# Attention block on one core: q and k as two float32r parts instead of three bf16 parts, and score matmuls as 64-row tiles in alternate array halves

## The chip, the cores and the metric

The kernel runs on one core of one Trainium2 chip. The metric is the device time of one execution in microseconds (us); lower is better.

## The reference, cut to what matters

x is (4, 1024, 128) in float32: 4096 tokens in four batches, 16 heads of 8 numbers each. The weights of the feed-forward part are 352 wide and quantised in blocks of 16.

```python
h = _layernorm(x, axis=-1) * (1 + ca) + sa
q = _split_heads(x @ Wq.T, b, s)              # of h; 16 heads of 8
k = _split_heads(x @ Wk.T + bk, b, s)
v = _split_heads(x @ Wv.T, b, s)
scores = jnp.einsum('bhqd,bhkd->bhqk', q, k) * scale
attn = jax.nn.softmax(scores, axis=-1)
out = jnp.einsum('bhqk,bhkd->bhqd', attn, v)
x = x + ga * (out.transpose(0, 2, 1, 3).reshape(b, s, DIM) @ Wo.T + bo)
h = _layernorm(x, axis=-1) * (1 + cb) + sb
h = silu(fp4_linear(h, w_gate)) * fp4_linear(h, w_up)
x = x + gb * fp4_linear(h, w_down)
```

## The kernel before, in words

**Work and tiles.** The order of each engine's work is written out by hand, with semaphores between the engines. The work is cut into 32 steps: `i = 4 * c + g`, where c is one of eight chunks of 512 query tokens and g is one of four groups of four heads. Each step goes over eight tiles of 128 keys (`kt`), and each of these over the four heads of the group (`r`). I call one `kt` a key tile and one `i` a step. Chunks 2 to 4 and 5 to 6 are hardware loops, the others are written out; `kind` is the code's name for the variant of a chunk.

**What one key tile does.** For each head, `scores` (L596) multiplies the keys with the queries into one of two PSUM banks `st`, and ScalarE's exp (L826) reads it into `prob`. Between these matmuls, `mx` (L552) computes the scores of a later step once more, in the other layout, into one of three PSUM banks `mx`, and VectorE's `mx_read` (L1087) reduces each 128x512 to 128 maxima. After the eight matmuls comes `weighted` (L609), the product of the probabilities and v of the key tile before it: four float32 matmuls of 512 columns, one in each strip of 32 array columns, into `o_ps`. Between the second and third head `others` puts the small matmuls: transposes (L509), the output projection (L684), the feed-forward part (L666, L700, L724), and the projections of q, k and v (L540 to L542) of a token tile twelve ahead. Their results are read by ScalarE's `side` and VectorE's `side`; GpSimd does most of the elementwise arithmetic of the feed-forward part.

**Three parts.** float32 q and k are written as the sum of three bf16 parts: `p_hi` rounds, GpSimd's `p_rest` (L930) subtracts, `p_mid` rounds, GpSimd's `p_lo` (L934) subtracts. A head's 8 numbers thus give 3 x 3 x 8 = 72 product rows. The parts go to DRAM (`write_parts`, L412 to L419; q is written three times over), and `load_step` (L421 to L429) reads them back with heads along the free dimension: `kop` has 72 rows of k parts in three DMAs, `qop` 72 rows of q parts in one, `vop` the values in one. Rows 96 and 97 of `qop` hold the negated maximum of each query in two parts, against ones in `kop`, so that the score matmul subtracts the maximum: it reads 98 rows, the maximum matmul 96. Rows 72 to 95 are zeros against ones.

**What sets the order around the change.** Semaphores: `scores` waits for the exp of two matmuls before (L595), and its first one of a step for the two rows of maxima (`s_sh`); `mx` waits for the reduce of three before. The rows of maxima come from a chain: the last maxima of the step, `m_row` on VectorE, a transpose `m_turn` and ScalarE's `m_neg` in key tile 5, `m_hi` and `m_lo` (L1102, L1106) on VectorE in key tile 6, and then two DMAs `write_shift` (L435) on SyncE's queue. SyncE issues every DMA, in order: in a step an input tile, the residual tile, `load_step` two steps ahead, every second step `write_parts`, the output tile, `write_shift`.

**The beginning.** Twelve token tiles are projected first. When the first eight are in DRAM, `load_step` of steps 0 and 1 runs, and PE and VectorE do 44 maxima matmuls and reduces (`MLEAD`) before the first scores.

Of the kernel before, what the change touches and what calls it, by code (L numbers as in the profile page):

```python
# [5 lines left out]
F32 = mybir.dt.float32  # L6
BF16 = mybir.dt.bfloat16
# [20 lines left out]
PARTS = 3  # L28
ROWS = PARTS * PARTS * HD
SHIFT = 96  # L30
SROWS = SHIFT + 2
MLEAD = 11
# [3 lines left out]
WRITES = 16 * 5  # L36
# [5 lines left out]
ONES = 0x3F803F80  # L42
# [70 lines left out]
def adaln_block(nc, x_d, wq_d, wk_d, bk_d, wv_d, wo_d, bo_d, wg_d, wu_d, wd_d, c_d, wmod_d, out_d):  # L113
# [17 lines left out]
    kparts_d = nc.dram_tensor("kparts", [PARTS, P, T], BF16, kind="Internal").ap()  # L131
    qparts_d = nc.dram_tensor("qparts", [PARTS, PARTS, P, T], BF16, kind="Internal").ap()
    vones_d = nc.dram_tensor("vones", [T, NH * VW], F32, kind="Internal").ap()

    with ExitStack() as ctx:
# [49 lines left out]
        qkr = sb("qkr", [P, SLOTS, 2, P])  # L185
# [10 lines left out]
        shift = sb("shift", [NR * QT, 2, P], BF16)  # L196
# [23 lines left out]
        xq2 = sb("xq2", [P, P])  # L220
# [16 lines left out]
        hq2 = sb("hq2", [P, FF])  # L237
# [33 lines left out]
        s_phi, s_pr, s_pmid, s_plo = sem("p_hi"), sem("p_rest"), sem("p_mid"), sem("p_lo")  # L271
# [59 lines left out]

        def own(t, slot):

            return t if isinstance(t, int) and t < PLEAD else slot
# [9 lines left out]
        def x_rounded(eng, tt, parity, n):  # L344
# [4 lines left out]
            tt(xq2[:, :], xq1[:, :], amg[:, :], ALU.subtract).then_inc(s_xq2, 1)  # L349
# [3 lines left out]
            tt(xq[:, :].rearrange("p (b k) -> p b k", k=16), xq2[:, :].rearrange("p (b k) -> p b k", k=16),  # L353
# [17 lines left out]
        def h_rounded(eng, tt, parity, n):  # L371
# [3 lines left out]
            tt(hq2[:, :], hq1[:, :], hmg[:, :], ALU.subtract).then_inc(s_hq2, 1)  # L375
# [3 lines left out]
            tt(hq[:, :].rearrange("p (b k) -> p b k", k=16), hq2[:, :].rearrange("p (b k) -> p b k", k=16),  # L379
# [4 lines left out]
        def _(sp):  # L384
# [21 lines left out]
            def write_parts(first, n, t, col, written):  # L406
# [7 lines left out]
                k, q = (parts[:, m, :, slots].rearrange("p s n t -> p s (n t)") for m in (1, 0))  # L414
# [6 lines left out]
            def load_step(slot, g, batch_col, chunk_col):  # L421

                rows = kparts_d.rearrange("s (d h) t -> (s d) h t", h=NH)[:, NR * g:NR * g + NR, :]
                for n in range(PARTS):
                    sp.dma_start(kop[24 * n:24 * n + 24, slot], rows[:, :, bass.ds(batch_col, S)]).then_inc(s_kq[slot], 16)
                rows = qparts_d.rearrange("s n (d h) t -> (s n d) h t", h=NH)[:, NR * g:NR * g + NR, :]
                sp.dma_start(qop[0:ROWS, slot], rows[:, :, bass.ds(chunk_col, CH)]).then_inc(s_kq[slot], 16)
                v = vones_d[bass.ds(batch_col, S), NR * VW * g:NR * VW * (g + 1)].rearrange("(k p) w -> p k w", p=P)
                sp.dma_start(vop[:, slot], v).then_inc(s_kq[slot], 16)  # L429

            def write_shift(slot, j):

                sp.wait_ge(s_mlo, value(j + 1))
                for n in range(2):
                    sp.dma_start(qop[SHIFT + n:SHIFT + n + 1, slot].rearrange("p r (q t) -> p (r q) t", t=P), shift[:, n, :])\  # L435
                        .then_inc(s_sh[slot], 16)
# [70 lines left out]
        def _(pe):  # L507
# [70 lines left out]
            for hg in range(MLEAD):  # L578
                if hg % KT == 0:

                    pe.wait_ge(s_kq[hg // KT], 80)
# [45 lines left out]
            def chunk(c, kind):  # L627
                for g in range(NG if kind < 8 else 7):
                    i = 4 * c + g
                    for kt in range(KT):  # L630
# [119 lines left out]
        def _(act):  # L750
# [37 lines left out]
            def p_mid(t, par):  # L788
                act.wait_ge(s_pr, value(t + 1))
                put(parts[:, :, 1, own(t, par)], qkr[:, par]).then_inc(s_pmid, 1)  # L790

# [59 lines left out]
            def side(c, kind, g, kt, i):  # L851
                if kt == 0 and has_p(kind) and not (kind == 0 and g == 0):
                    p_mid(i + PLEAD - 1, (g + 3) % 4)
# [51 lines left out]
            for _ in segments(act, chunk):  # L905
                p_mid(NT - 1, SLOTS - 1)
# [3 lines left out]
        def _(pool):  # L910
# [8 lines left out]
            for slot in (2, 3):  # L919
                nc.gpsimd.memset(kop[:, slot].bitcast(U32), ONES).then_inc(s_const, 1)  # L920
# [6 lines left out]
            def p_rest(t, par):  # L927

                pool.wait_ge(s_phi, value(t + 1))
                tt(qkr[:, par], qk[:, par], parts[:, :, 0, own(t, par)], ALU.subtract).then_inc(s_pr, 1)  # L930

            def p_lo(t, par):
                pool.wait_ge(s_pmid, value(t + 1))
                tt(parts[:, :, 2, own(t, par)], qkr[:, par], parts[:, :, 1, own(t, par)], ALU.subtract).then_inc(s_plo, 1)  # L934

            p_rstd(0, 0)
            for t in range(PLEAD + 3):
# [405 lines left out]
```

## Time and profile before

| | |
|---|---|
| median of 3 runs | 1010.2 us (1007.6 to 1010.28) |
| span of the profiled execution | 1007.2 us |
| PE busy | 927.1 us (92%) |
| VectorE (DVE) busy | 845.5 us (84%) |
| ScalarE (ACT) busy | 700.6 us (70%) |
| GpSimd (POOL) busy | 366.9 us (36%) |
| moved by DMA | 56.8 MB, 56 GB/s |

The profile page gives no time of its own for the profiled execution beside its span; the span is 0.4 us under the fastest of the three runs, 3.0 us under their median. PE is the record of matmuls, PEld that of weight loads, which overlap with them. Matmul records overlap one another too: the start of one to the start of the next is what it costs, and its own length is longer. A float32 matmul leaves two records, so the 1024 float32 matmuls of L609 show as 2048. PEclk is the granted clock, 1.00 for 2.4 GHz and 0.50 for 1.2 GHz.

### The profile page before, as it was taken

Reading aid. Unit: us, or ns where it says so; the run is one execution under the profiler, and the core shown is the slowest. Engines: PE = TensorE matmul, PEld = TensorE weight load, DVE = VectorE, ACT = ScalarE, POOL = GpSimd, SP = SyncE. Lnnn points to the kernel's source line nnn. Section 1 sums busy time; section 2 is a strip of 40 time slices with the busy share of each in tenths; the row PEclk is TensorE's granted clock in tenths of the full one; section 3 lists DMA queues with packets and bytes.
Section 4 is the critical chain, followed back from the end, with each engine's and each line's share of the span. In section 5 each row is a group of like instructions: output and inputs, shape, how many; then the busy total and the mean of one; then the engine's idle time right before and its main releaser. Section 6 shows DMA issues by size and latency. Waiting matters only on the chain.

```text
span 1007.2 us, 20124 instructions
## 1 busy us (share of the span) xinstructions
PE 927.1 (92%) x5050; PEld 339.0 (34%) x5050; DVE 845.5 (84%) x1938; ACT 700.6 (70%) x1566; POOL 366.9 (36%) x629
## 2 busy tenths in 40 slices
PE   5399999999999998999979999999999999999854
PEld 3212222333333333333323333333333333333332
DVE  7899998889888887888868888788989899894375
ACT  4206777777887886777758777677777777778622
POOL 5500000124444443344434444333433344444442
PEclk9759999999999999899979999999999999999856
DMA  2822232323232322123232220322222222200000
GB/s 81 217 89 45 45 82 45 85 48 85 50 88 49 88 51 51 44 46 86 50 85 50 62 68 10 85 48 49 48 47 44 47 47 48 48 7 6 11 14 9
DMA packets 97860, 56.80 MB, mean 56 GB/s; under 512 B 39844, under 2 KB 88424, under 8 KB 97768
## 3 DMA queue, kind: packets, MB, share of 16 engines
q1 hardware_dynamic: 97768, 55.81, 23.8%
q8 instruction: 28, 0.46, 0.2%
q14 instruction: 64, 0.52, 0.2%
HBM read 38.49 MB, written 17.04 MB: 55 GB/s over the span
## 4 chain that ended last, share of the span: by engine, by line
PE 74%; DVE 10%; ACT 7%; issue 5%; DMA 1%; POOL 1%; SPq 1%; ACTq 1%; DVEq 0%; POOLq 0%
PE st L596 23%; PE o_ps L609 22%; PE mx L552 18%; ACT prob L826 5%; DVE mpart L1087 4%; PE a_ps L509 2%; PE b_ps L666 2%; PE b_ps L700 2%; PE b_ps L724 1%; PE b_ps L509 1%; PE a_ps L684 1%; DMA vop<-vones 1%; ACT sg L752 0%; SPq L417 0%; PE mx L532 0%
## 5 line engine op out<-in xcount | busy, mean ns | idle before, releaser
L1087 DVE TENSOR_REDUCE mpart<-mx 128x1 f32<-128x512 f32 x1024 | 668.3, 679 | 102.8 <-PE mx L552 90.4
L826 ACT ACTIVATE prob<-st 128x512 f32<-128x512 f32 x1024 | 556.0, 596 | 187.0 <-PE st L596 177.9
L552 PE MATMUL mx<-kop,qop 96*128 96x512 bf16 x1024 | 402.1, 394 | 22.0 <-DMA vop<-vones 13.1
L596 PE MATMUL st<-qop,kop 98*128 98x512 bf16 x1024 | 395.7, 388 | 13.8 <-ACT prob L826 6.5
L609 PE MATMUL o_ps<-prob,vop 128*9 128x512 f32 x2048 | 271.1, 602 | 0.2 <-ACT osb L752 0.2
L596 PEld LDWEIGHTS st<-qop,kop 98*128 98x128 bf16 x1024 | 98.9, 97 | 374.2 <-ACT prob L826 311.4
L552 PEld LDWEIGHTS mx<-kop,qop 96*128 96x128 bf16 x1024 | 100.9, 99 | 93.9 <-DVE mpart L1087 38.8
L609 PEld LDWEIGHTS o_ps<-prob,vop 128*9 128x9 f32 x2048 | 30.7, 88 | 101.7 <-issue 86.2
L976 POOL TENSOR_TENSOR yg<-y,gate_tab 128x128 f32<-128x128 f32 x32 | 14.8, 463 | 132.4 <-ACT y L752 132.2
L996 POOL TENSOR_TENSOR ars<-ave,negpow 128x1 f32<-128x1 f32 x32 | 18.2, 569 | 94.3 <-DVE ave L1269 94.3
L925 POOL TENSOR_TENSOR prs<-pve,negpow 128x1 f32<-128x1 f32 x32 | 18.1, 566 | 78.1 <-DVE pve L1075 78.1
L930 POOL TENSOR_TENSOR qkr<-qk,parts 128x256 f32<-128x256 f32 x32 | 21.4, 668 | 64.7 <-ACT parts L752 63.9
L347 POOL TENSOR_TENSOR xq<-xq,amg 128x128 f32<-128x128 f32 x27 | 12.2, 453 | 65.5 <-DVE amg L1287 65.5
L752 ACT ACTIVATE mneg<-a_ps 16x128 f32<-16x128 f32 x32 | 8.2, 255 | 36.7 <-PE a_ps L509 36.7
L359 POOL TENSOR_TENSOR tg<-sg,gate 128x352 f32<-128x352 f32 x27 | 25.2, 934 | 23.2 <-ACT sg L752 23.0
L1004 POOL TENSOR_TENSOR ah<-axn,cb_tab 128x128 f32<-128x128 f32 x32 | 15.1, 472 | 45.0 <-DVE axn L1272 45.0
L364 POOL TENSOR_TENSOR hh<-tg,up 128x352 f32<-128x352 f32 x27 | 25.0, 927 | 15.2 <-ACT up L752 15.1
L341 POOL TENSOR_TENSOR xq<-h,ainv 128x128 f32<-128x128 f32 x27 | 10.9, 402 | 45.6 <-DVE ainv L1302 45.6
L373 POOL TENSOR_TENSOR hq<-hq,hmg 128x352 f32<-128x352 f32 x26 | 24.3, 933 | 2.9 <-DVE hmg L1287 2.9
L375 POOL TENSOR_TENSOR hq<-hq,hmg 128x352 f32<-128x352 f32 x26 | 24.4, 937 | 2.0
L934 POOL TENSOR_TENSOR parts<-qkr,parts 128x256 bf16<-128x256 f32 x32 | 21.8, 682 | 8.7 <-ACT parts L752 8.5
L992 POOL TENSOR_TENSOR a<-a,gate_tab 128x128 f32<-128x128 f32 x32 | 14.6, 456 | 27.9 <-ACT a L752 27.9
(169 smaller groups left out, 968.0 us busy)
## 6 DMA issues: line engine op xcount, KB each, us to landing
kop<-kparts SPq DMA_DIRECT2D x96, 192.0 KB
qop<-qparts SPq DMA_DIRECT2D x32, 288.0 KB
qparts<-parts SPq DMA_DIRECT2D x36, 192.0 KB, 2.7
vop<-vones SPq DMA_DIRECT2D x32, 144.0 KB
qparts<-parts SPq DMA_DIRECT2D x6, 384.0 KB, 4.8
kparts<-parts SPq DMA_DIRECT2D x12, 192.0 KB, 2.7
xres<-in_L_attn_x SPq DMA_DIRECT2D x32, 64.0 KB, 1.8
out<-res SPq DMA_DIRECT2D x32, 64.0 KB, 1.6
```

The lines of the kernel that those rows point to most:

```text
L359: tt(tg[:, :], sg[:, :], gc[:, :], ALU.mult).then_inc(s_tg, 1)
L364: tt(hh[:, :], tg[:, :], uc[:, :], ALU.mult).then_inc(s_hh, 1)
L373: tt(hq1[:, :], hq0[:, :], hmg[:, :], ALU.add).then_inc(s_hq1, 1)
L375: tt(hq2[:, :], hq1[:, :], hmg[:, :], ALU.subtract).then_inc(s_hq2, 1)
L509: return nc.tensor.transpose(out, in_, ident[0:rows, 0:rows])
L552: nc.tensor.matmul(mx_ps[u % 3][:, :], qop[0:SHIFT, slot, head, q * P:(q + 1) * P], kop[0:SHIFT, slot, head, half * 512:(half + 1) * 512], ...
L596: nc.tensor.matmul(st_ps[n % 2 if isinstance(n, int) else r % 2][:, :], kop[0:SROWS, g, r, kt * P:(kt + 1) * P], qop[0:SROWS, g, r, :], st ...
L609: last = nc.tensor.matmul(o_ps[32 * r:32 * r + VW, :], vop[:, slot, k, r * VW:(r + 1) * VW], prob[:, k % 2, r, :], start=(k == 0), stop=(k ...
L826: nc.scalar.activation(prob[:, kt % 2, r, :], st_ps[r % 2][:, :], ACT.Exp, scale=SCALE)\
L930: tt(qkr[:, par], qk[:, par], parts[:, :, 0, own(t, par)], ALU.subtract).then_inc(s_pr, 1)
L934: tt(parts[:, :, 2, own(t, par)], qkr[:, par], parts[:, :, 1, own(t, par)], ALU.subtract).then_inc(s_plo, 1)
L1087: v.tensor_reduce(mpart[:, par, u // 2, u % 2:u % 2 + 1], mx_ps[u % 3][:, :], AX_X, ALU.max).then_inc(s_mxr, 1)
```

## The change

q and k are kept as two parts of type float32r. `p_mid` and `p_rest` are gone: `p_hi` rounds and one GpSimd subtraction gives the other part. A head has 2 x 2 x 8 = 32 product rows, row 32 is a zero against a one, and rows 33 and 34 hold the maximum's two parts: the maximum matmul reads 33 rows and the score matmul 35. Two heads of a group stand in partitions 0 to 34, the other two in 64 to 98. `scores` takes its first two heads from the lower half and `mx` beside them from the upper, then the other way round. `write_parts` has three DMAs in place of five, `load_step` thirteen in place of five, `write_shift` four in place of two. Two scratch tiles go (`xq2`, `hq2`); their steps write in place.

```diff
-PARTS = 3
+PARTS = 2
 ROWS = PARTS * PARTS * HD
-SHIFT = 96
+MROWS = ROWS + 1
+SHIFT = MROWS
 SROWS = SHIFT + 2
+HALF = 64
-WRITES = 16 * 5
+WRITES = 16 * 3
+LOADS = 16 * 13
...
-        parts = sb("parts", [P, 2, PARTS, PLEAD, P], BF16)
+        parts = sb("parts", [P, 2, PARTS, PLEAD, P], F32R)
-        kop = sb("kop", [P, NG, NR, S], BF16)
-        qop = sb("qop", [P, NG, NR, CH], BF16)
+        kop = sb("kop", [P, NG, NR // 2, S], F32R)
+        qop = sb("qop", [P, NG, NR // 2, CH], F32R)
...
+        def mx_of(hg, r):
+
+            return (2 if r < 2 else 0) + hg // QT, hg % QT
...
-                for m in range(PARTS):
-                    sp.dma_start(qparts_d[:, m, :, cols].rearrange("s p t -> p s t"), q).then_inc(written, 16)
+                sp.dma_start(qparts_d[:, :, cols].rearrange("s p t -> p s t"), q).then_inc(written, 16)
...
-                for n in range(PARTS):
-                    sp.dma_start(kop[24 * n:24 * n + 24, slot], rows[:, :, bass.ds(batch_col, S)]).then_inc(s_kq[slot], 16)
...
+                for half in range(2):
...
+                    for n in range(PARTS):
+                        at = half * HALF + n * PARTS * HD
+                        for again in range(PARTS):
+                            sp.dma_start(kop[at + again * HD:at + (again + 1) * HD, slot].bitcast(F32), k_rows[n]).then_inc(s_kq[slot], 16)
+                        sp.dma_start(qop[at:at + PARTS * HD, slot].bitcast(F32), q_rows).then_inc(s_kq[slot], 16)
...
-                head, q, half = u // 8, u // 2 % QT, u % 2
+                (head, q), half = mx_of(hg, r), r % 2
+                base = head // 2 * HALF
...
-                nc.tensor.matmul(mx_ps[u % 3][:, :], qop[0:SHIFT, slot, head, q * P:(q + 1) * P],
-                                 kop[0:SHIFT, slot, head, half * 512:(half + 1) * 512], start=True, stop=True).then_inc(s_mx, 1)
+                nc.tensor.matmul(mx_ps[u % 3][:, :], qop[base:base + MROWS, slot, head % 2, q * P:(q + 1) * P],
+                                 kop[base:base + MROWS, slot, head % 2, half * 512:(half + 1) * 512], start=True, stop=True).then_inc(s_mx, 1)
...
-                nc.tensor.matmul(st_ps[n % 2 if isinstance(n, int) else r % 2][:, :], kop[0:SROWS, g, r, kt * P:(kt + 1) * P],
-                                 qop[0:SROWS, g, r, :], start=True, stop=True).then_inc(s_st, 1)
+                nc.tensor.matmul(st_ps[n % 2 if isinstance(n, int) else r % 2][:, :], kop[base:base + SROWS, g, r % 2, kt * P:(kt + 1) * P],
+                                 qop[base:base + SROWS, g, r % 2, :], start=True, stop=True).then_inc(s_st, 1)
```

PE's own order stays as it was; the change moves instructions on SyncE's queue and on GpSimd. On SyncE's queue, in step 0 and at the start of step 1, this stood before (L435 is `write_shift`, L404 an input tile, L425 to L429 `load_step`):

```order
L435 DMA qop<-shift 1x16x128 x2
L404 DMA xin<-in_L_attn_x 128x128
L425 DMA kop<-kparts 24x4x1024 x3
L427 DMA qop<-qparts 72x4x512
L429 DMA vop<-vones 128x8x36
L435 DMA qop<-shift 1x16x128 x2
```

At the same place of the changed kernel, from the last two of the four k and q groups of one `load_step` on (L432 to L435 are `load_step`, L443 is `write_shift`, L407 the input tile):

```order
L432 DMA kop<-kparts 8x2x1024 x2
L433 DMA qop<-qparts 16x2x512
L432 DMA kop<-kparts 8x2x1024 x2
L433 DMA qop<-qparts 16x2x512
L435 DMA vop<-vones 128x8x36
L443 DMA qop<-shift 1x8x128 x4
L407 DMA xin<-in_L_attn_x 128x128
```

The order of the pieces is the same, but a step's loads are thirteen issues and its rows of maxima four.

On GpSimd, in the beginning, while the first token tiles are split, before (L925 is `p_rstd`, L930 `p_rest`, L934 `p_lo`):

```order
L930 TENSOR_TENSOR qkr<-qk,parts 128x256
L925 TENSOR_TENSOR prs<-pve,negpow 128x1
L930 TENSOR_TENSOR qkr<-qk,parts 128x256
L934 TENSOR_TENSOR parts<-qkr,parts 128x2x128
L925 TENSOR_TENSOR prs<-pve,negpow 128x1
L930 TENSOR_TENSOR qkr<-qk,parts 128x256
```

And at the same place of the changed kernel (L929 is `p_rstd`, L934 the one subtraction, `p_lo`):

```order
L934 TENSOR_TENSOR parts<-qk,parts 128x2x128
L929 TENSOR_TENSOR prs<-pve,negpow 128x1
L934 TENSOR_TENSOR parts<-qk,parts 128x2x128
L929 TENSOR_TENSOR prs<-pve,negpow 128x1
L934 TENSOR_TENSOR parts<-qk,parts 128x2x128
```

A token tile has two GpSimd instructions in place of three.

## Rows read from the trace of the kernel before

**Rows 1.** The page's head, engines' busy time, and the chain that ended last

```profile
span 1007.2 us, 20124 instructions
PE 927.1 (92%) x5050; PEld 339.0 (34%) x5050; DVE 845.5 (84%) x1938; ACT 700.6 (70%) x1566; POOL 366.9 (36%) x629
...
PE 74%; DVE 10%; ACT 7%; issue 5%; DMA 1%; POOL 1%; SPq 1%; ACTq 1%; DVEq 0%; POOLq 0%
```

**Rows 2.** The costliest groups: busy us, mean ns of one, idle before, releaser

```profile
L1087 DVE TENSOR_REDUCE mpart<-mx 128x1 f32<-128x512 f32 x1024 | 668.3, 679 | 102.8 <-PE mx L552 90.4
L826 ACT ACTIVATE prob<-st 128x512 f32<-128x512 f32 x1024 | 556.0, 596 | 187.0 <-PE st L596 177.9
L552 PE MATMUL mx<-kop,qop 96*128 96x512 bf16 x1024 | 402.1, 394 | 22.0 <-DMA vop<-vones 13.1
L596 PE MATMUL st<-qop,kop 98*128 98x512 bf16 x1024 | 395.7, 388 | 13.8 <-ACT prob L826 6.5
```

**Rows 3.** Windows: us, busy PE PEld DVE ACT POOL, PEclk, DMA, GB/s

```profile
40.00:76.00 36.00, 25.50 (x45) 4.55 (x45) 33.91 (x57) 0.27 (x1) 0.00 (x0) 0.50 0.44 110
...
107.00:133.00 26.00, 25.59 (x142) 7.22 (x140) 24.91 (x46) 19.19 (x42) 1.89 (x3) 1.00 0.24 51
...
544.65:571.64 26.99, 26.82 (x161) 10.26 (x164) 23.82 (x58) 21.61 (x50) 12.35 (x21) 1.00 0.21 46
780.00:806.00 26.00, 25.77 (x149) 9.10 (x147) 23.24 (x53) 19.77 (x44) 10.23 (x18) 1.00 0.21 45
...
916.80:944.00 27.20, 24.38 (x133) 7.39 (x132) 4.42 (x20) 23.59 (x51) 12.29 (x21) 1.00 0.03 8
```

**Rows 4.** Timeline of PE, second half of one key tile: start, length

```profile
552.77 0.60 PE L509 MATMUL a_ps<-ident,osb 128*128 128x128 f32 x4
553.21 0.38 PE L596 MATMUL st<-qop,kop 98*128 98x512 bf16 x1
...
553.87 0.38 PE L552 MATMUL mx<-kop,qop 96*128 96x512 bf16 x1
554.18 1.04 PE L609 MATMUL o_ps<-prob,vop 128*9 128x512 f32 x8
555.16 0.39 PE L596 MATMUL st<-qop,kop 98*128 98x512 bf16 x1
```

**Rows 5.** Timeline of PE in the last step, which has no maxima matmuls

```profile
918.24 1.05 PE L609 MATMUL o_ps<-prob,vop 128*9 128x512 f32 x8
...
941.42 1.04 PE L609 MATMUL o_ps<-prob,vop 128*9 128x512 f32 x8
```

**Rows 6.** Timeline of DVE in one step; brackets: idle before

```profile
546.21 0.69 DVE L1087 TENSOR_REDUCE mpart<-mx 128x1 f32<-128x512 f32 x1 [0.66 <-PE mx L552]
546.82 0.28 DVE L1291 TENSOR_REDUCE amax<-h 128x8 f32<-128x128 f32 x1
```

**Rows 7.** SyncE's issues, L435's landing, PE's next step (timelines, source), SyncE's longest wait

```profile
568.55 1.15 SPq L435 DMA_DIRECT2D qop<-shift  x2
...
571.58 1.16 SPq L425 DMA_DIRECT2D kop<-kparts  x3
...
DMA to landing us min/median/max: 1.6/1.7/3.1
...
572.55 0.39 PE L596 MATMUL st<-qop,kop 98*128 98x512 bf16 x1
...
SPq L435 <- DVE shift L1106: 342.4, 32, 21.5
```

**Rows 8.** The beginning: GpSimd's timeline, one of SyncE's issues (chain), PE's first maxima

```profile
24.18 0.67 POOL L934 TENSOR_TENSOR parts<-qkr,parts 128x256 bf16<-128x256 f32 x1
...
26.00 0.67 POOL L934 TENSOR_TENSOR parts<-qkr,parts 128x256 bf16<-128x256 f32 x1
...
36.78 0.65 SPq L417
...
48.53 18.72 PE L552 MATMUL mx<-kop,qop 96*128 96x512 bf16 x32 [13.14 <-DMA vop<-vones]
```

More of the change, by code:

```diff
@@ L6 @@
 F32 = mybir.dt.float32
-BF16 = mybir.dt.bfloat16
+F32R = mybir.dt.float32r
 U32 = mybir.dt.uint32
@@ L195, in adaln_block @@
         mneg = sb("mneg", [NR * QT, P])
-        shift = sb("shift", [NR * QT, 2, P], BF16)
+        shift = sb("shift", [NR * QT, 2, P], F32R)
         osb = sb("osb", [P, CH])
@@ L270, in adaln_block @@
         s_pT, s_pxm, s_pqkv, s_pqk = sem("p_turned"), sem("p_mod"), sem("p_qkv"), sem("p_qkv_out")
-        s_phi, s_pr, s_pmid, s_plo = sem("p_hi"), sem("p_rest"), sem("p_mid"), sem("p_lo")
+        s_phi, s_plo = sem("p_hi"), sem("p_lo")
         s_pwr = [sem(f"p_written{n}") for n in range(SLOTS // 2)]
@@ L434, in write_shift @@
                 for n in range(2):
-                    sp.dma_start(qop[SHIFT + n:SHIFT + n + 1, slot].rearrange("p r (q t) -> p (r q) t", t=P), shift[:, n, :])\
-                        .then_inc(s_sh[slot], 16)
+                    for half in range(2):
+                        at, rows = half * HALF + SHIFT + n, slice(half * NR * QT // 2, (half + 1) * NR * QT // 2)
+                        sp.dma_start(qop[at:at + 1, slot].bitcast(F32).rearrange("p r (q t) -> p (r q) t", t=P), shift[rows, n, :].bitcast(F32))\
+                            .then_inc(s_sh[slot], 16)
             sp.wait_ge(s_ffz, 1)
@@ L905, in _ @@
             for _ in segments(act, chunk):
-                p_mid(NT - 1, SLOTS - 1)
+                pass
         @block.gpsimd
@@ L925, in p_rstd, with p_lo @@
                 tt(prs[:, par, :], pve[:, par, :], negpow[:, :], ALU.pow).then_inc(s_prs, 1)
-            def p_rest(t, par):
+            def p_lo(t, par):
                 pool.wait_ge(s_phi, value(t + 1))
[L930 to L934, printed above, removed]
+                tt(parts[:, :, 1, own(t, par)], qk[:, par], parts[:, :, 0, own(t, par)].bitcast(F32), ALU.subtract).then_inc(s_plo, 1)
             p_rstd(0, 0)
-            for t in range(PLEAD + 3):
+            for t in range(PLEAD + 2):
                 if t + 1 < PLEAD:
                     p_rstd(t + 1, (t + 1) % SLOTS)
-                if 1 < t < PLEAD + 2:
-                    p_rest(t - 2, (t - 2) % SLOTS)
-                if t > 2:
-                    p_lo(t - 3, (t - 3) % SLOTS)
+                if t > 1:
+                    p_lo(t - 2, (t - 2) % SLOTS)
             pool.wait_ge(s_tab, TABS)
@@ L1025, in _ @@
             v.memset(o_ps[:, :], 0.0).then_inc(s_const, 1)
-            v.memset(kop[64:P, 0].bitcast(U32), ONES).then_inc(s_const, 1)
-            v.memset(kop[64:P, 1].bitcast(U32), ONES).then_inc(s_const, 1)
+            for slot in range(2):
+                v.memset(kop[:, slot].bitcast(F32), 1.0).then_inc(s_const, 1)
             dve.wait_ge(s_cth, 1)
@@ L1086, in mx_read @@
                 dve.wait_ge(s_mx, value(32 * j + u + 1))
[L1087 removed]
+                head, q = mx_of(hg, r)
+                v.tensor_reduce(mpart[:, par, head * QT + q, r % 2:r % 2 + 1], mx_ps[u % 3][:, :], AX_X, ALU.max).then_inc(s_mxr, 1)
             def m_row(j, par):
@@ L1105, in m_lo @@
                 dve.wait_ge(s_mhi, value(j + 1))
-                v.tensor_tensor(shift[:, 1, :], mneg[:, :], shift[:, 0, :], ALU.subtract).then_inc(s_mlo, 1)
+                v.tensor_tensor(shift[:, 1, :], mneg[:, :], shift[:, 0, :].bitcast(F32), ALU.subtract).then_inc(s_mlo, 1)
             def p_hi(t, slot):
@@ L1110, in p_hi @@
                 v.tensor_copy(parts[:, :, 0, t], qk[:, slot]).then_inc(s_phi, 1)
-            def p_mid(t, slot):
-                dve.wait_ge(s_pr, t + 1)
-                v.tensor_copy(parts[:, :, 1, t], qkr[:, slot]).then_inc(s_pmid, 1)
-            for t in range(PLEAD + 4):
+            for t in range(PLEAD + 3):
                 if t < PLEAD:
@@ L1125, in _ @@
                     p_hi(t - 3, (t - 3) % SLOTS)
-                if t >= 4:
-                    p_mid(t - 4, (t - 4) % SLOTS)
                 if t < NG:
-                    v.memset(qop[64:P, t].bitcast(U32), 0).then_inc(s_const, 1)
+                    v.memset(qop[:, t].bitcast(U32), 0).then_inc(s_const, 1)
             def ff_quant(step):
```

43 lines of the change are left out of this document (16 added, 27 removed).

## The prediction

> **What bounds the kernel now.** I read the page's head first, then the chain that ended last. PE is busy for 927 of 1007 us, and 74% of the chain lies on it; VectorE follows with 10%, although it is busy for 845 us [rows 1]. The groups show where the two meet. VectorE's reduces take 668 us, and of the 103 us that it idles before them 90 end when a maxima matmul ends. ScalarE idles 178 us before its exps for a score matmul [rows 2]. Both wait for PE, so PE bounds.
>
> Then the windows, a step each. In a step with projections and feed-forward work (27.0 us) PE has 26.8 us, VectorE 23.8, ScalarE 21.6. In a step after the projections have ended (26.0 us) PE has 25.8, VectorE 23.2. In steps 0 to 3, where VectorE also quantises the weights, VectorE is busy for 24.9 of 26.0 us beside a PE of 25.6 [rows 3]. So there is a second bound close behind the first, and in the first four steps it is already there.
>
> PE's timeline says what a key tile costs. Score and maxima matmuls follow at a pitch of 0.22 us (from 553.21 to 553.87 are three of them). From the last to `weighted` it is 0.31, and `weighted` takes 0.98 until the next score matmul; four transposes of `others` add 0.44 [rows 4]. A key tile without others is thus 8 x 0.22 + 0.09 + 0.98 = 2.83 us of PE. `weighted` also shows that matmuls in different parts of the array run side by side: eight records of 512 columns end in 1.04 us.
>
> **PE after the change.** Every score matmul stands beside a maxima matmul of the other half. If both halves stream together, and one float32r matmul takes the time of one bf16 matmul, four pitches of 0.22 go in each key tile: 0.88 us, 7.0 us a step. Neither has a row. A float32r matmul lies between the bf16 matmul's 0.22 and a float32 matmul, of which four side by side take 0.98, so that one streams for about that time. I take 0.22: a float32 matmul leaves two records, one for each piece of its weights, while a part that is rounded already is one piece. The overlap lies between none and whole; I take whole, because the strips of `weighted` overlap so. In a sentence of its own: the Trainium skill, "FP8 and Floating Point Precision", TensorE Precision Notes, gives true FP32 four passes and has a reduced precision that truncates what is read, which would be one pass; no run here shows it.
>
> What is then left on PE has a direct witness. Step 31 has scores, `weighted` and others, but no maxima matmuls at all, which is what the whole overlap would make of every step. Its eight key tiles take 941.42 - 918.24 = 23.2 us [rows 5], held by the ping-pong with ScalarE over two banks. So PE and ScalarE together allow 23.2 us a step, 3.8 less than now.
>
> The clock stays in that step: PEclk is 1.00 with this very pattern [rows 3]. So I cost the clock at nothing.
>
> Switches between kinds of tiles are new: `others` use the whole array, and stand now between 64-row tiles. The one switch that the trace has, into `weighted`, costs 0.31 - 0.22 = 0.09 us [rows 4]. Seven of eight key tiles have others, so 14 switches make 1.3 us a step on PE. In my forecast they lie beside VectorE's work, since with 0.44 us of others the third score still waits for the first exp. In sentences of their own: the Trainium skill, "TensorEngine Tiling (Array Packing)", Key Properties, says that changing the tiling mode drains TensorE. Taken as the whole drain, a record less its streaming (0.38 - 0.22 = 0.16), it would make a switch dearer; in the four key tiles with the longest others about 0.5 us a step would come through, and 26 such steps would make the sum below 970 in place of 957. The row of 0.09 speaks for the cheap one.
>
> **VectorE becomes the bound.** Its records of a step make 23.8 us. A reduce with a wait behind it shows 0.69, but the next instruction can start 0.61 after [rows 6]; with some 6 waits a step (200 in all) the need is about 23.3 us, and 22.7 without projections. Its work is hardly changed. It does not run gapless: the best stretch, step 1, has 24.9 of 26.0, or 96%, so I take 23.3 / 0.96 = 24.3 and 22.7 / 0.96 = 23.6.
>
> **The rows of maxima.** This is what is late next. `write_shift` was two issues in 1.15 us, and each lands 1.7 us after it is issued. PE needed them at 572.55, 4.0 us after 568.55 [rows 7]; two issues need 0.6 + 1.7 = 2.3. Four need 3 x 0.58 + 1.7 = 3.4. When VectorE bounds, PE waits for reduces and follows right behind: from `m_lo` to the first scores of the next step are two reduces (1.2), a matmul and `weighted` (1.3), about 2.5 us. So PE stalls for 0.9 us. Behind that wait stand the scores and maxima of the next step. VectorE has three banks of reduces left when it begins and runs dry only for the end: I take 0.6 us a step (bounds 0 and 0.9). That gives 24.9 and 24.2 us.
>
> **The loads.** Thirteen issues of 0.39 are 5.0 us of SyncE where five were 1.9. They are needed in key tile 5 of the following step, some 17 us later, and SyncE waits 342 us in 32 waits for `m_lo` alone, 10.7 a step [rows 7]: hidden. Without this slack they would cost 3.1 a step.
>
> **The splitting.** ScalarE loses one instruction a tile and GpSimd one. Both idle beside PE, and both stay less busy than VectorE; nothing.
>
> **The beginning.** One token tile passes every 1.82 us, with GpSimd's three instructions filling the time [rows 8]; two of them fill 1.25. VectorE loses `p_mid` too. I take 0.4 us for each of the eight tiles that the loads wait for, 3.2. Three groups of writes save two issues of 0.65 each, 3.9, of which I count the last two groups, 2.6. Eight more load issues before the first maxima cost 3.1. From 48.53 on VectorE's reduces set the pace, at 18.72 / 32 = 0.59 us and PEclk 0.50 [rows 3, 8]: unchanged. The first `write_shift` adds 1.2, with nothing to hide it. Sum: -1.5 (bounds -8 and +4).
>
> **The sum.** Steps 4 to 19: 16 x (27.0 - 24.9) = 33.6. Steps 20 to 29: 10 x (26.0 - 24.2) = 18. Steps 0 to 3: VectorE is full already, and the later rows of maxima take what little PE gives; nothing. Steps 30 and 31, the end and the gaps at the loops' edges: nothing, since the maxima matmuls are few there. Beginning 1.5. Together 53 us. The profiled span becomes 1007.2 - 53 = 954; the span of now stands 3.0 under the median of 1010.2. Against the median I forecast 1010.2 - 53 = 957 us. The case's own bounds: without any loss beside VectorE's 23.3 and 22.7, and 8 from the beginning, 1010 - 59 - 33 - 8 = 910; with dear switches and 0.5 us more of coupling a step (three engines near 24 us with two and three banks between them), 957 + 13 + 13 + 5.5 = 989.
>
> **The rivals.** *The halves don't overlap* (or float32r streams twice as long and they do; the sum is the same). PE keeps its 27.0 us a step, and the switches are no longer hidden: 26 steps x 1.3 = 34 us more, less 1.5 from the beginning: about 1043 us, slower. It decides at the point where a pair costs more than about 0.40 us instead of 0.44 now: (0.44 - 0.40) x 4 x 8 is just the 1.3. For it: no row has two row tiles at once. Against it: the strips overlap almost wholly. 12%.
>
> *float32r is streamed as float32.* Four pairs of 0.87 a key tile in place of 1.76: 1.7 us x 8 x 30 = 410, about 1420 us. For it: both are read as four bytes. Against it: the second record of float32. 4%.
>
> *The coupling eats half.* PE's queue is in order; a stall of the maxima's rows stops scores and maxima together, and ScalarE with 21.6 us of work has only two banks. If steps come to 26 and 25.1, 1010 - 16 - 9 = 985, and 998 with the dear switches on top. For it: ScalarE is at 80% now and would be at 88. Against it: step 31 at 23.2 and step 1 at 96%. 12%.
>
> *PE falls to the slow clock* more often, because it waits more. At 1.2 GHz a pair is 0.43 and `weighted` near 1.9, about 4.4 us a key tile with others. Each 10% of the time there costs some 30 us. Against it: step 31. 2%.
>
> **How the numbers follow.** Forecast 70%, coupling 12%, the three slow ones 18% together, of which the clock could also end level. A measurement of this kernel can tell 0.3%, 3 us. Faster by more: 0.81; within: 0.03; slower: 0.16. The range reaches down to 924: the forecast without the stall for the rows of maxima (26 x 0.6 = 16), with half of VectorE's gaps (13) and a better beginning (4); below it, down to 910, every loss would have to be gone, for which I leave 3%. It reaches up to 1000, the end of the coupling case. Outside are the slow cases and that remainder, 21% in all.
>
> **What would show it.** Right: PE busy well below VectorE; the chain that ended last mostly on VectorE's reduces; score and maxima records starting within some 0.02 us of each other; VectorE at 95% or more in steps 4 to 29, steps of 24.9 and 24.2 us; a wait of PE for qop<-shift near 0.9 us in most steps; PEclk 1.00 there. Wrong: a pair that still takes 0.44 us, two records for each float32r matmul, or VectorE's idle time for PE as long as before.

## The result, and the profile after

The changed kernel takes 1156.4 us (median of 4 runs, 1120.4 to 1186.6) against 1008.9 us (1005.8 to 1010.3) for the kernel before on the same chip; the ratio is 1.118, interval 1.109 to 1.127. Ratios, here and below, compare the runs that lie within 1.5% of the fastest of their kernel. The changed kernel is slower by 12%, where 957 us was forecast. Its runs spread by 6% because the clock that PE was granted differs from run to run, from 0.744 to 0.809 of full speed; the kernel before has 0.940 to 0.954 in all of its runs. The profiled execution is the run of 1120.4 us, with a span of 1118.6 us and a clock of 0.809 (before: 0.943).

The page's head and the chain of the changed kernel, against [rows 1]:

```profile
span 1118.6 us, 20544 instructions
...
PE 1012.7 (91%) x5050; PEld 402.1 (36%) x5050; DVE 847.6 (76%) x1926; ACT 699.8 (63%) x1546; POOL 350.2 (31%) x597
...
PEclk9655975579999998999799998998789955655565
...
PE 70%; ACT 8%; DVE 8%; issue 5%; DMA 4%; SPq 3%; POOL 1%; ACTq 1%; DVEq 0%; POOLq 0%
```

PE is still the bound, and more so: it is busy for 1013 us, 86 more than before, although its matmuls now run in pairs. The third line shows what has changed beside it. It is the granted clock in 40 slices of 28 us, and 5 is the slow clock: ten slices have it, in the beginning, around 170 to 220 us and in the end. The page of the kernel before has it in two, one at each end.

The costliest groups, against [rows 2]:

```profile
L1084 DVE TENSOR_REDUCE mpart<-mx 128x1 f32<-128x512 f32 x1024 | 672.4, 679 | 183.3 <-PE mx L561 175.4
L832 ACT ACTIVATE prob<-st 128x512 f32<-128x512 f32 x1024 | 555.6, 596 | 300.2 <-PE st L606 290.1
```

VectorE and ScalarE do the same work in the same time, and wait longer for PE: VectorE 175 us where it waited 90, ScalarE 290 where it waited 178.

Windows of the changed kernel (us, busy PE PEld DVE ACT POOL, PEclk, DMA share, GB/s), two where the clock is whole and the others around its first falls and in the last steps, against [rows 3]:

```profile
145.00:150.00 5.00, 4.55 (x31) 1.37 (x30) 4.84 (x12) 3.63 (x7) 0.55 (x1) 1.00 0.64 155
150.00:155.00 5.00, 4.55 (x20) 1.38 (x20) 3.94 (x7) 2.20 (x5) 0.00 (x0) 0.76 0.00 2
155.00:200.00 45.00, 43.70 (x168) 14.83 (x168) 28.44 (x50) 23.20 (x49) 1.28 (x2) 0.50 0.15 23
...
572.56:599.42 26.86, 26.28 (x160) 11.08 (x156) 24.09 (x58) 21.37 (x49) 11.85 (x20) 1.00 0.27 43
...
1020.00:1040.00 20.00, 20.00 (x63) 7.51 (x56) 1.14 (x4) 9.44 (x20) 4.15 (x7) 0.50 0.03 7
```

There are two things to see. First, the clock falls near 152 us, in the middle of dense work (PE 4.55 of 5 us busy before and while it falls), and then stays at 1.2 GHz although PE is busy for 43.7 of the next 45 us. It is slow again in the last steps: step 31, the witness of the prediction, ran at 1.00 before [rows 3] and here at 0.50. Second, where the clock is whole, a step takes 26.9 us. That is one step, from one issue of `write_shift` to the next, and it is hardly shorter than before [27.0 in rows 3].

PE's timeline at full clock, against [rows 4]:

```profile
583.01 0.50 PE L606 MATMUL st<-qop,kop 35*128 35x512 f32 x1
583.01 0.50 PE L561 MATMUL mx<-kop,qop 33*128 33x512 f32 x1
583.35 0.39 PE L606 MATMUL st<-qop,kop 35*128 35x512 f32 x1
583.35 0.39 PE L561 MATMUL mx<-kop,qop 33*128 33x512 f32 x1
583.67 0.66 PE L517 MATMUL a_ps<-ident,osb 128*128 128x128 f32 x4
584.27 0.50 PE L606 MATMUL st<-qop,kop 35*128 35x512 f32 x1
584.36 0.49 PE L561 MATMUL mx<-kop,qop 33*128 33x512 f32 x1
```

The halves do overlap: both records of a pair start at 583.01, and again at 583.35. But the second pair starts 0.34 after the first, not 0.22, and a first record is 0.50 long where a following one is 0.39.

### The profile page after: what moved, and what is told of

Read it like the earlier page. It is cut to its first block, busy times and chain, and to the rows that moved or that the text cites. A ratio compares the mean times of both kernels' runs of the same rounds, so it can differ in the third digit from the quotient of the medians.

```text
span 1118.6 us, 20544 instructions
## 1 busy us (share of the span) xinstructions
PE 1012.7 (91%) x5050; PEld 402.1 (36%) x5050; DVE 847.6 (76%) x1926; ACT 699.8 (63%) x1546; POOL 350.2 (31%) x597
## 4 chain that ended last, share of the span: by engine, by line
PE 70%; ACT 8%; DVE 8%; issue 5%; DMA 4%; SPq 3%; POOL 1%; ACTq 1%; DVEq 0%; POOLq 0%
PE st L606 31%; PE o_ps L619 23%; ACT prob L832 6%; PE a_ps L517 3%; DVE mpart L1084 3%; SPq L443 3%; DMA qop<-shift 3%; PE b_ps L676 2%; PE b_ps L710 2%; PE mx L561 2%; PE b_ps L734 1%; PE a_ps L694 1%; PE b_ps L517 1%; DVE shift L1103 1%; DMA vop<-vones 1%
## 5 line engine op out<-in xcount | busy, mean ns | idle before, releaser
L606 PE MATMUL st<-qop,kop 35*128 35x512 f32 x1024 | 473.1, 527 | 47.1 <-ACT prob L832 30.5
L561 PE MATMUL mx<-kop,qop 33*128 33x512 f32 x1024 | 474.8, 531 | 18.1 <-DMA vop<-vones 13.2
L606 PEld LDWEIGHTS st<-qop,kop 35*128 35x128 f32 x1024 | 193.3, 214 | 451.9 <-ACT prob L832 299.2
L619 PE MATMUL o_ps<-prob,vop 128*9 128x512 f32 x2048 | 326.1, 715 | 0.3
L561 PEld LDWEIGHTS mx<-kop,qop 33*128 33x128 f32 x1024 | 194.7, 213 | 32.6 <-DVE mpart L1084 17.8
L929 POOL TENSOR_TENSOR prs<-pve,negpow 128x1 f32<-128x1 f32 x32 | 18.1, 565 | 102.5 <-DVE pve L1071 102.5
L934 POOL TENSOR_TENSOR parts<-qk,parts 128x256 fp32r<-128x256 f32 x32 | 23.7, 740 | 64.2 <-ACT parts L762 60.5
L676 PE MATMUL b_ps<-wdT,hqT 128*128 128x128 f32 x150 | 28.3, 335 | 0.0
L676 PEld LDWEIGHTS b_ps<-wdT,hqT 128*128 128x128 f32 x150 | 22.9, 228 | 11.1 <-issue 11.1
L517 PE MATMUL a_ps<-ident,osb 128*128 128x128 f32 x128 | 26.0, 337 | 0.0
L710 PE MATMUL b_ps<-wgT,xqT 128*128 128x352 f32 x54 | 25.9, 565 | 0.0
```

The costliest lines, as they stand in the source:

```text
L517: return nc.tensor.transpose(out, in_, ident[0:rows, 0:rows])
L561: nc.tensor.matmul(mx_ps[u % 3][:, :], qop[base:base + MROWS, slot, head % 2, q * P:(q + 1) * P], kop[base:base + MROWS, slot, head % 2, h ...
L619: last = nc.tensor.matmul(o_ps[32 * r:32 * r + VW, :], vop[:, slot, k, r * VW:(r + 1) * VW], prob[:, k % 2, r, :], start=(k == 0), stop=(k ...
L676: last = nc.tensor.matmul(bank(kind, "down")[:, 0:P], hqT[0:rows, m, :], wdT[0:rows, m, :], start=(m == 0), stop=(m == FT - 1))
L710: nc.tensor.matmul(bank(kind, "gate")[:, 0:FF], xqT[:, :], wgT[:, 0:FF], start=True, stop=True).then_inc(s_gate, 1)
L934: tt(parts[:, :, 1, own(t, par)], qk[:, par], parts[:, :, 0, own(t, par)].bitcast(F32), ALU.subtract).then_inc(s_plo, 1)
```

## The experiments

**The theories.** Each theory has a letter here and, in some expectations, a word. C (ROWS): the loss is PE's clock, which falls because the matmuls read few rows of the array. T (TYPE): the loss is the type; a float32r matmul costs more than a bf16 one. R: the later rows of maxima. O: the overlap or the switching between tiles costs what it gains; DUTY is the form of it in which the clock falls because matmuls that run side by side leave PE streaming for a smaller share of the time. The first four kernels cross type and overlap. The expectations name kernels by label: e1 to e4 are kernels 1 to 4, e5_f32r_padded is kernel 5, e6_bf16_six is 6, e10_bf16_padded is 9. Kernels 1 to 4 ran on one chip, 5 to 8 on a second and 9 to 12 on a third; the kernel before, run beside them on each, took 1009.8, 1009.0 and 1008.7 us, at a clock of 0.940 to 0.954.

**1. bf16 in place of float32r.** q and k are held as two bf16 parts only, so they are rounded more coarsely than in the reference; rows and halves are those of the change.

```diff
-F32R = mybir.dt.float32r
+F32R = mybir.dt.bfloat16
```

> The changed kernel with bf16 in place of float32r everywhere (two bf16 parts, so q and k are kept to about 16 bits), halves still alternating. Theory ROWS (the clock is granted by how much of the array the matmuls use, and 35 rows beside 33 are too few): mean clock stays near 0.81 or below, time 1080 us or more. Theory TYPE (float32r is what costs: its weight load, or how it is counted): clock 0.93 or more, pair pitch 0.22 us at full clock, time 960 to 1000. Theory DUTY (running side by side leaves PE streaming for too small a share of the time): clock 0.81 or below, as streaming gets shorter still.

1011.3 us (992.2 to 1031.1), ratio 0.989 (0.985 to 0.993), clock 0.845 to 0.893. Pairs follow at 0.23:

```profile
600.35 0.39 PE L606 MATMUL st<-qop,kop 35*128 35x512 bf16 x1
600.58 0.38 PE L606 MATMUL st<-qop,kop 35*128 35x512 bf16 x1
```

So the type is one part of the loss, but the clock is still low without it. Neither ROWS nor TYPE was met: the time and the clock lie between the two.

**2. The changed kernel with score and maxima matmuls in the same half.**

```diff
-            return (2 if r < 2 else 0) + hg // QT, hg % QT
+            return (0 if r < 2 else 2) + hg // QT, hg % QT
```

> The changed kernel with float32r, but score and maxima matmul of a pair in the same half, so that they can't run side by side. ROWS: clock as low as in the changed kernel or lower (35 rows at a time), 1150 us or more. TYPE: clock low too, 1150 or more. DUTY: clock back at 0.93 or more, time 1020 to 1080, bound by PE.

1832.5 us, ratio 1.815 (1.810 to 1.819), clock 0.512 to 0.515. DUTY is out: with no two matmuls at once the clock is lower and not higher. How low it would go, no theory had said.

**3. float32r over the whole array.** Every matmul reads rows 0 to 97 or 99 of both operands, so its scores are the sum of two heads' scores. The rows of maxima move with it: to rows 98 and 99 for two heads, and to rows 101 and 102, which no matmul reads, for the other two. Everything else is as in the change.

```diff
-qop[base:base + MROWS, slot, head % 2, q * P:(q + 1) * P]
+qop[0:98, slot, head % 2, q * P:(q + 1) * P]
-kop[base:base + SROWS, g, r % 2, kt * P:(kt + 1) * P]
+kop[0:100, g, r % 2, kt * P:(kt + 1) * P]
```

> float32r, but each matmul reads 98 (scores 100) rows of the array: both halves of the operands at once, so each product is the sum of two heads' scores and the heads above r=1 repeat those below; the softmax is of that sum. ROWS: clock back at 0.93 or more, time 1020 to 1080. TYPE: clock low, 1150 or more. DUTY: clock 0.93 or more.

1056.7 us (1055.1 to 1062.6), ratio 1.048 (1.043 to 1.052), clock 0.951 to 0.960. Without any overlap it is 100 us faster than the changed kernel (7% by the ratios), at a clock as high as that of the kernel before. TYPE as a cause of the low clock is out.

**4. bf16 parts (as in 1) in the same half (as in 2).**

> Two bf16 parts (as in e1) and both matmuls of a pair in the same half: 35 rows at a time, one after the other, the order of the kernel before with fewer rows. ROWS: clock low, 1100 us or more, although nothing else than the rows (and two drains a key tile) differs from the kernel before. TYPE and DUTY: clock 0.93 or more, 1005 to 1045.

1725.5 us, ratio 1.709 (1.705 to 1.713), clock 0.514 to 0.517. Its timeline of PE and windows are the clearest evidence of the case:

```profile
1028.08 0.60 PE L606 MATMUL st<-qop,kop 35*128 35x512 bf16 x1
1028.48 0.63 PE L561 MATMUL mx<-kop,qop 33*128 33x512 bf16 x1
1028.91 0.63 PE L606 MATMUL st<-qop,kop 35*128 35x512 bf16 x1
1029.34 0.63 PE L561 MATMUL mx<-kop,qop 33*128 33x512 bf16 x1
```

```profile
180.00:200.00 20.00, 20.00 (x65) 4.79 (x62) 11.24 (x17) 8.98 (x19) 0.67 (x1) 0.50 0.08 22
600.00:620.00 20.00, 20.00 (x63) 4.50 (x59) 10.67 (x28) 8.70 (x17) 4.53 (x9) 0.50 0.10 22
...
1400.00:1420.00 20.00, 20.00 (x61) 4.79 (x59) 8.47 (x17) 8.88 (x19) 4.72 (x8) 0.50 0.01 3
```

PE has a matmul under way in every one of these 20 us, at a pitch of 0.43 us, and is held at 1.2 GHz to the end. The kernel before has the same order of the same number of bf16 matmuls, one at a time, with 96 and 98 rows each, and has 0.94. Neither a gap nor the type explains that. What is left is that the matmuls read fewer rows, and read them in one half of the array. Kernels 5, 11 and 12 keep the halves and change the rows alone. Theory C predicts that rows without content would bring the clock back.

**5. The changed kernel with its rows filled up.** The maxima matmul reads 62 rows, the score matmul 64. The added rows are zeros against ones: results, records and DMAs stay what they were.

```diff
-MROWS = ROWS + 1
+MROWS = 62
```

> The changed kernel with its matmuls reading 62 and 64 rows of their half instead of 33 and 35; the added rows are zeros against ones, as rows 72 to 95 were in the kernel before. If the clock goes by the rows that a matmul reads (ROWS): clock back at 0.93 or more, time 990 to 1015, since in the changed kernel's stretches at 2.4 GHz a step takes about 26.8 us, no less than before. If it goes by rows that hold something (power or data): no change, about 0.81 and 1120 to 1190 us.

1008.7 us (1001.7 to 1012.7), ratio 0.9995 (0.997 to 1.002), clock 0.933 to 0.946. One number takes back the whole loss.

**6. Three bf16 parts in halves.** The parts of the kernel before in the halves of the change, but six of the nine products (48 rows, filled up to 62 and 64); it leaves out the three smallest products of parts.

```diff
+PAIRS = ((0, 0), (0, 1), (0, 2), (1, 0), (1, 1), (2, 0))
...
+                    for n in range(PARTS):
+                        for again in range(PARTS - n):
+                            sp.dma_start(kop[at + again * HD:at + (again + 1) * HD, slot], k_rows[n]).then_inc(s_kq[slot], 16)
+                        rows = (PARTS - n) * HD
+                        sp.dma_start(qop[at:at + rows, slot], q_rows[0:rows]).then_inc(s_kq[slot], 16)
+                        at += rows
```

> The kernel before with its three bf16 parts, but six of the nine products of parts a head (48 rows, the three smallest products left out), in alternate halves, reading 62 and 64 rows; nineteen loads a step. ROWS: clock 0.93 or more; pairs at 0.22 us without the float32r weight load; 965 to 990 us, faster than both kernels. If bf16 in halves still loses the clock: 990 to 1030, as with 33 and 35 rows of bf16.

966.7 us (963.2 to 967.4), ratio 0.959 (0.957 to 0.961), clock 0.928 to 0.939.

**7 and 8. The kernel before with other row counts:** 72 and 74 rows (`SHIFT = 72`), and 126 and 128 (`SHIFT = 126`), one matmul at a time over the whole array.

> The kernel before, whole-array matmuls, reading 72 and 74 rows instead of 96 and 98 (the rows of maxima moved from 96 to 72; only zeros left out). ROWS: mean clock falls from 0.947, to 0.6 to 0.9, time 1040 to 1500. Otherwise 1005 to 1012, the same.

> The kernel before reading 126 and 128 rows (rows of maxima moved to 126; only zeros against ones added). ROWS: the clock comes back sooner after the beginning and the loops' edges, mean 0.95 to 0.98, 995 to 1008 us. Otherwise the same.

1012.4 us (1010.3 to 1019.7), ratio 1.005 (1.003 to 1.007), clock 0.934 to 0.944; and 1008.3 us (1004.7 to 1011.5), ratio 0.999 (0.998 to 1.001), clock 0.943 to 0.962. The expectation of ROWS for 72 and 74 rows (a clock of 0.6 to 0.9, 1040 us or more) was wrong: from 72 rows on, over the whole array, rows hardly matter. The small shifts of the clock go the way of C, but the runs overlap (0.934 to 0.944, 0.940 to 0.954, 0.943 to 0.962).

**9. bf16 parts (as in 1) with the rows filled up (as in 5).** It is kernel 5 but for the type (and with it the bytes of its loads).

> The changed kernel with two bf16 parts in place of two float32r parts, reading 62 and 64 rows (e5_f32r_padded with only the type changed). If float32r's longer weight load is what keeps e5_f32r_padded at the time of the kernel before: 955 to 970 us, 40 us or more under it. If the time lies elsewhere (loads, rows of maxima): 1000 us or more.

959.0 us (958.4 to 959.2), ratio 0.951 (0.949 to 0.952), clock 0.934 to 0.936. At the same clock the type costs 1008.7 - 959.0 = 50 us. PE's timeline and weight loads of this kernel at full clock, and the weight loads of kernel 5:

```profile
583.74 0.39 PE L606 MATMUL st<-qop,kop 64*128 64x512 bf16 x1
583.74 0.39 PE L561 MATMUL mx<-kop,qop 62*128 62x512 bf16 x1
583.96 0.38 PE L606 MATMUL st<-qop,kop 64*128 64x512 bf16 x1
583.97 0.38 PE L561 MATMUL mx<-kop,qop 62*128 62x512 bf16 x1
584.27 0.55 PE L517 MATMUL b_ps<-ident,hq 128*128 128x128 f32 x3
```

```profile
583.73 0.09 PEld L606 LDWEIGHTS st<-qop,kop 64*128 64x128 bf16 x1 [0.86 <-ACT prob L832]
```

```profile
582.82 0.18 PEld L606 LDWEIGHTS st<-qop,kop 64*128 64x128 f32 x1 [0.49 <-ACT prob L832]
582.82 0.18 PEld L561 LDWEIGHTS mx<-kop,qop 62*128 62x128 f32 x1
582.93 0.19 PEld L606 LDWEIGHTS st<-qop,kop 64*128 64x128 f32 x1
```

Here is the pair at 0.22 that the prediction wanted. A float32r weight load takes 0.18 us against 0.09 in bf16. It shows where no matmul runs ahead of it: the first record of a run is 0.50 and not 0.39 long, so each run of pairs starts 0.11 late. With two such runs in a key tile that is 0.22 us, 1.8 a step, and more where a score waits for its exp and so begins a run of its own. The steps with projections show 26.9 - 25.5 = 1.4 us, by the issues of `write_shift` in kernels 5 and 9; that the difference to 1.8 lies beside VectorE's work is argued, not shown. From the first of these issues to the last it makes 43 of the 50 us (843.0 against 800.0). The other 7 come before the first of them (71.6 against 64.6 us into the span), where kernel 9 loads half the bytes (32 KB a DMA in place of 64) and its first maxima matmul starts at 37.5 us in place of 45.7: that part is not the weight load's. In a sentence of its own: the Trainium skill, "TensorE: Matmul & The Clock Gate", Weight-path perf modes, says that a fast weight load exists only for types other than FP32 and measures about 2x; 0.18 against 0.09 agrees, and puts float32r on the FP32 side.

**10. Kernel 6 with two issues for the rows of maxima.** One DMA writes both halves' row at once, with a step of 64 partitions.

```diff
-                    for half in range(2):
-                        at, rows = half * HALF + SHIFT + n, slice(half * NR * QT // 2, (half + 1) * NR * QT // 2)
-                        sp.dma_start(qop[at:at + 1, slot].rearrange("p r (q t) -> p (r q) t", t=P), shift[rows, n, :])\
-                            .then_inc(s_sh[slot], 16)
+                    rows = qop[SHIFT + n:SHIFT + n + HALF + 1:HALF, slot].rearrange("p r (q t) -> p (r q) t", t=P)
+                    sp.dma_start(rows, shift[:, n, :]).then_inc(s_sh[slot], 16)
```

> e6_bf16_six with the rows of maxima written by two DMAs, each into two partitions 64 apart, in place of four. If the later rows of maxima cost what the prediction took (0.6 us a step, 16 us together): 945 to 955 us. If they cost what PE's recorded waits for them say, a few us: 958 to 966.

939.1 us (936.4 to 940.3), ratio 0.931 (0.929 to 0.933), clock 0.940 to 0.950: the fastest, 28 us under kernel 6 and 7% under the kernel before. It is faster than either expectation. The waits for the rows of maxima, of kernel 6 and then of kernel 10 (us in total, times, longest):

```profile
PEld st L611 <- DMA qop<-shift: 21.5, 11, 3.2
PE st L611 <- DMA qop<-shift: 20.4, 16, 2.7
```

```profile
PEld st L609 <- DMA qop<-shift: 8.5, 9, 1.6
PE st L609 <- DMA qop<-shift: 1.1, 1, 1.1
```

41.9 us of waiting went down to 9.6. SyncE's issues of one step, kernel 6 and kernel 10, show how:

```profile
557.98 2.75 SPq L448 DMA_DIRECT2D qop<-shift  x4
```

```profile
549.60 1.10 SPq L447 DMA_DIRECT2D qop<-shift  x2
```

And a step with projections, and two without, as windows of kernel 10:

```profile
549.60:574.98 25.38, 24.38 (x164) 8.48 (x156) 23.71 (x58) 21.56 (x51) 12.32 (x21) 1.00 0.15 38
629.46:678.03 48.57, 45.86 (x302) 14.26 (x298) 47.61 (x107) 40.23 (x86) 21.16 (x36) 1.00 0.15 38
```

Without projections two steps are 48.6 us with VectorE busy for 47.6, or 98%: there VectorE is the bound that the prediction named. With projections it has 23.7 of 25.4 us beside a PE of 24.4, and neither fills the step.

**11. The changed kernel with 48 and 50 rows** (`MROWS = 48`).

> The changed kernel reading 48 and 50 rows. If the clock follows rows gradually: between the changed kernel (0.81, 1120 us and more) and e5_f32r_padded (0.94, 1009 us): 0.88 and 1030 to 1060. If there is one level that suffices and 48 reaches it: 0.93 and 1005 to 1015.

1026.4 us (1023.3 to 1040.8), ratio 1.016 (1.014 to 1.019), clock 0.897 to 0.917: between 35 and 64 rows, in clock and in time.

**12. Kernel 9 in the same half** (the edit of 2): 62 and 64 rows, one matmul at a time.

> e10_bf16_padded with both matmuls of a pair in the same half. Against e4_bf16_same (33 and 35 rows, clock 0.51, 1725 us) only the rows differ. ROWS: 62 rows at a time are near the 72 that kept 0.94, so clock 0.85 to 0.94 and 1020 to 1080 us; the difference to e10_bf16_padded is then what side by side is worth, 60 us or more. If the clock needs two matmuls at once: 0.51 and 1700 us.

1222.1 us (1094.9 to 1253.5), clock 0.769 to 0.902. A ratio is not to be had from runs that differ so much. Even the best of them has a lower clock than every run of kernel 9, and the others lie far from the 0.514 of kernel 4, which has 33 and 35 rows. So the clock does not need two matmuls at once, but three of four runs are under what ROWS expected. In the profiled execution the clock goes to and fro between its two levels while PE is busy all the time:

```profile
180.00:200.00 20.00, 19.64 (x109) 5.42 (x108) 16.11 (x31) 14.41 (x32) 1.63 (x3) 1.00 0.21 56
500.00:520.00 20.00, 20.00 (x58) 5.35 (x51) 8.98 (x18) 8.59 (x21) 3.29 (x6) 0.50 0.02 6
```

**All together,** in the order of the granted clock (lowest and highest of the runs; the time is the median):

| kernel | rows a matmul reads | how | clock | us |
|---|---|---|---|---|
| 2, float32r | 33, 35 | one at a time | 0.512 to 0.515 | 1832.5 |
| 4, bf16 | 33, 35 | one at a time | 0.514 to 0.517 | 1725.5 |
| the change, float32r | 33, 35 | in pairs | 0.744 to 0.809 | 1156.4 |
| 12, bf16 | 62, 64 | one at a time | 0.769 to 0.902 | 1222.1 |
| 1, bf16 | 33, 35 | in pairs | 0.845 to 0.893 | 1011.3 |
| 11, float32r | 48, 50 | in pairs | 0.897 to 0.917 | 1026.4 |
| 5, float32r | 62, 64 | in pairs | 0.933 to 0.946 | 1008.7 |
| 9, bf16 | 62, 64 | in pairs | 0.934 to 0.936 | 959.0 |
| 7, bf16 | 72, 74 | one at a time | 0.934 to 0.944 | 1012.4 |
| before, bf16 | 96, 98 | one at a time | 0.940 to 0.954 | 1008.9 |
| 8, bf16 | 126, 128 | one at a time | 0.943 to 0.962 | 1008.3 |
| 3, float32r | 98, 100 | one at a time | 0.951 to 0.960 | 1056.7 |

## Why the prediction was wrong

**The step that failed most: "So I cost the clock at nothing".** It rested on step 31, which keeps PEclk at 1.00 "with this very pattern". The pattern was the same in time, but not on the array: its score matmuls read 98 rows, those of the change 35. The runs show that the clock follows the rows (kernels 2 and 4 against before, 5 and 11 against the change, which differ from it in nothing but rows of zeros). In the changed kernel step 31 runs at 0.50. The rival *PE falls to the slow clock* was the right mechanism, with 2% of the chance and for the wrong reason: it was to come from waiting, and it came while PE was busy (43.7 of the 45 us after its first fall). Its price was a little low. By the mean clock the profiled execution spends 2 x (1 - 0.809) x 1118.6 = 427 us at 1.2 GHz, that of kernel 5 2 x (1 - 0.939) x 1009.3 = 123 us, and it is 1118.6 - 1009.3 = 109 us longer: 36 us for each 100 at the slow clock, where 30 was named for 10% of the time, some 100 us. One step that lies wholly at 0.50 takes 38.1 us from one `write_shift` to the next (163.3 to 201.4); the same step of kernel 5 takes 25.5.

**The second: "I take 0.22" for a float32r matmul.** It streams at 0.22 and leaves one record, as argued; but its weight load is twice as long as bf16's and is not hidden at the start of a run. I looked at the streaming only. The type costs 50 us, 959.0 against 1008.7 at about one clock, and 43 of them lie in the steps. Across the whole array kernel 3 is 48 us over kernel 8 (1056.7 against 1008.3), but it has the thirteen loads and the four issues of the change as well, so that is not the type alone. Either failure alone undoes the gain or most of it: kernel 5 has the type only (ratio 0.9995), kernel 1 the clock only (0.989).

**The overlap: right.** Pairs start within 0.01 us of each other, and with bf16 they follow at 0.22. That *the halves don't overlap* is shown wrong, and so is *float32r is streamed as float32*.

**What would have come without these two.** Kernel 9 is the changed kernel with a cheap weight load and a whole clock, and takes 959.0 us where 957 was forecast. That the two meet is luck in part, since the terms are not the forecast's. The issues of `write_shift` in its trace stand 25.5 us apart with projections (forecast 24.9) and mostly 25.5 without (forecast 24.2). In the kernel before they are 27.0 and 26.4 apart; the 26.0 that the forecast took for a step without projections is the width of a window in [rows 3] and not a step. So a step gains 1.5 or 0.9 us where 2.1 or 1.8 was forecast. Two terms make up for it. The first `write_shift` comes 9.3 us earlier than before (64.6 against 73.9 us into the span), where 1.5 was forecast; the changed kernel's comes 1.0 us earlier. And the gaps at the loops' edges were put at nothing: the four steps in which a hardware loop begins or goes round (the first steps of chunks 3 to 6) take 34.7, 36.1, 32.1 and 28.4 us before and 27.6, 28.9, 29.9 and 27.6 in kernel 9, 17 us less together, of which plain steps would have gained 5. In the kernel before, the clock falls to 0.50 in such a gap; in kernel 9 it doesn't in this execution. A window of the kernel before in its first long gap, and the clock of both kernels, before and then kernel 9:

```profile
400.00:405.00 5.00, 3.98 (x14) 1.42 (x16) 3.94 (x12) 2.91 (x6) 1.03 (x2) 0.50 0.38 79
```

```profile
PEclk9759999999999999899979999999999999999856
```

```profile
PEclk9759999999999999999999999999999999999855
```

**The rows of maxima: right in kind, too small in size.** Four issues take 2.74 us (572.56 in the changed kernel) where two took 1.15 [rows 7]. The forecast charged 0.6 us a step, 16 in all; the change from kernel 6 to 10 gives back 28. The wait of PE or its weight load was 1.6 us each time it occurred (41.9 in 27). The cost is not spread as the forecast had it: steps with projections go from 25.5 to 25.4 us, those without from 25.5 to 24.3, and the last three intervals between the issues from 75.1 to 68.4 together. In the changed kernel itself the stall is 27.8 us in 21 waits.

**VectorE as the next bound: right, with the coupling half there.** Without projections it is reached, 24.3 us a step in kernel 10 (forecast 24.2, with a stall that this kernel hardly has). With projections the step stays at 25.4, between the forecast's 24.9 and the 26 of *the coupling eats half*.

**The cheap switches and the hidden loads** held as far as they can be seen: from the second pair to the transposes are 0.31 us in kernel 9, as into `weighted` before [rows 4]; the one wait for `load_step` in the changed kernel is that of the first maxima, 13.2 us, as before [13.14 in rows 8].

**What stays open.** What of the rows the chip counts was not separated: the pairs and the single matmuls don't fall on one line (33 and 35 rows in pairs, 68 together, give 0.74 to 0.89, while 62 and 64 alone give 0.77 to 0.90, and 72 and 74 alone 0.94), and the changed kernel and kernel 1, with the same rows, differ by some 0.09 in clock. The denser pairs of bf16 may do that; no run tells. That matmuls of one half of the array count for less than matmuls over the whole of it, whatever their rows, is a rival for the distance between kernels 12 and 7, and no kernel reads some 64 rows in both ways. Each kernel with few rows ran on one chip only. Why one program's clock differs from run to run is open as well. Why a step of kernel 10 with projections takes 25.4 us, where no engine is busy for more than 24.4, is open too. Whether two float32r parts could have their weight loads hidden by another order was not tried.

## What to carry to other kernels

Before matmuls are cut to fewer rows, compare the rows that they read with those of the witness, and not only its timing; where the granted clock falls while TensorE is busy, fill the rows up with zeros. Up to 64 rows of a half they cost no time in these runs and gave back 148 us of medians (the ratio went from 1.118 to 0.9995). The price of a matmul's type has two parts, the streaming and the weight load at the start of a run; read both from a record that has nothing ahead of it. Small one-row DMAs that a chain waits for should be merged into one with a partition step.

## What the hardware showed that was not expected

- TensorE was held at 1.2 GHz for nearly a whole kernel (38 of 40 slices of its page) while it was busy for 97% of the span (kernel 4: 1670.8 of 1724.0 us), with matmuls of 33 and 35 rows and 512 columns at a pitch of 0.43 us. In sentences of their own: the Trainium skill, "TensorE: Matmul & The Clock Gate", Part 1, says that the clock is set by how busy the engine has been. These runs disagree, since 97% busy gave 0.514 and 92% busy with 98 rows gave 0.943; the measurement decides.
- Rows that multiply zeros count: kernel 5 adds nothing else and goes from 0.744 to 0.809 up to 0.933 to 0.946.
- The granted clock fell inside dense work, with no gap of PE over 0.5 us near the fall at 152 us in the changed kernel, and stayed down for the 45 us that follow.
- Two matmuls of 62 and 64 rows side by side take the time of one: 0.22 us from pair to pair.
- One DMA over two partitions 64 apart costs SyncE 0.55 us (1.10 for two), as much as one over a single partition (1.15 for two before [rows 7]).
